# Third projection moved into the first mix, two attention tiles turned by the DMA, and half a cast moved to GpSimd

### Which function is being tuned?

```python
# per batch
query, key = ctx @ Wq.T + bq, ctx @ Wk.T + bk        # 512 x 128 each
attention = softmax(query @ key.T)                   # 512 x 512
x = x + layernorm(x) @ attention.T
y = layernorm(x)
top2 = top_k(y @ W_gate.T, 2)                        # 8 experts
x = x + relu(y @ W_up.T) @ W_down.T + sum(softmax(top2)) * (y @ W_expert)
```

### What does the change do?

- Attention tiles 2 and 3 of the first batch are no longer transposed by TensorE. ScalarE and VectorE scale and split them into `attn`, and two DMA transposes, placed on the queue after the load of wup, turn them into `attnT`.
- The third batch's context is loaded before wup, and its projection (`project_third`) stands before `mix_first`, with buffers of its own for the result (`qk2_hi`, `qk2_lo`).
- `mix_first` finishes row tiles 0 and 1 first, in column quarters: the third quarter of both, then the fourth quarter of both; then tiles 2 and 3 as before.
- Three matmuls of the second batch's projection move in between the first energies.
- The cast of the second half of the first xT moves from ScalarE to GpSimd, and the second half of the expert weight's scaling from GpSimd to ScalarE.

```diff
@@ -48,6 +48,9 @@
...
         qk_lo = sb("qk_lo", [P, 2, L], PART)
+        qk2_hi = sb("qk2_hi", [P, 2, L], PART)
+        qk2_lo = sb("qk2_lo", [P, 2, L], PART)
@@ -192,6 +202,9 @@
...
+        def qk_of(b):
+            return (qk2_hi, qk2_lo) if b == 2 else (qk_hi, qk_lo)
         halves = (slice(0, KT // 2), slice(KT // 2, KT))
@@ -248,14 +261,18 @@
...
             sp.dma_start(wexpg[:], Wexpg).then_inc(wexp_in, 16)
+            load_ctx(2)
             sp.dma_start(wup[:], WupT).then_inc(wup_in, 16)
+            for m in (2, 3):
+                sp.wait_ge(attn0_split, m - 1)
+                sp.dma_start_transpose(attnT[:, :, m * P:(m + 1) * P], attn[:, m, :]).then_inc(attnT0_in[m - 2], 16)
             load_xT(1)
...
                 load_x(b + 1)
-                if b + 2 < B:
-                    load_ctx(b + 2)
+                if b == 1:
+                    load_ctx(3)
                 turn_attn(b + 1)
@@ -284,12 +301,15 @@
...
+            def second_high(w, c, i, first=False):
+                pe.matmul(proj_bank(1, i)[:], w[:, c, i, :], ctx_hi[1][:, c, :], start=first, stop=False)
             def project_second_high():
-                for c in range(CT):
-                    pe.wait_ge((ctx1a_hi_ready, ctx1b_hi_ready)[c], 1)
-                    for i in range(2):
-                        pe.matmul(proj_bank(1, i)[:], wqk_hi[:, c, i, :], ctx_hi[1][:, c, :], start=(c == 0), stop=False)
-                        pe.matmul(proj_bank(1, i)[:], wqk_lo[:, c, i, :], ctx_hi[1][:, c, :], start=False, stop=False)
+                second_high(wqk_lo, 0, 1)
+                pe.wait_ge(ctx1b_hi_ready, 1)
+                for i in range(2):
+                    second_high(wqk_hi, 1, i)
+                    second_high(wqk_lo, 1, i)
@@ -299,17 +319,29 @@
...
+            def project_third():
+                pe.wait_ge(ctx_hi_ready, 1)
+                for i in range(2):
+                    for c in range(CT):
+                        pe.matmul(proj_bank(2, i)[:], wqk_hi[:, c, i, :], ctx_hi[0][:, c, :], start=(c == 0), stop=False)
+                        pe.matmul(proj_bank(2, i)[:], wqk_lo[:, c, i, :], ctx_hi[0][:, c, :], start=False, stop=False)
+                pe.wait_ge(ctx_split, 2 * CT)
+                for i in range(2):
+                    for c in range(CT):
+                        mm = pe.matmul(proj_bank(2, i)[:], wqk_hi[:, c, i, :], ctx_lo[0][:, c, :],
+                                       start=False, stop=(c == CT - 1))
+                    mm.then_inc(proj_ready, 1)
             def energies(b, tiles):
-                pe.wait_ge(qk_split, b * 2)
+                pe.wait_ge(qk_split, 4 if b <= 2 else 6)
+                hi, lo = qk_of(b)
                 for m in tiles:
-                    if b == 1:
-                        pe.wait_ge(turned_split, KT)
-                    else:
+                    if b >= 2:
                         pe.wait_ge(out_ready, (b - 2) * LT + m + 1)
                     rows = slice(m * P, m * P + P)
-                    product(energy_bank(b, m)[:], lambda k: qk_hi[:, 0, rows], lambda k: qk_lo[:, 0, rows],
-                            lambda k: qk_hi[:, 1, :], lambda k: qk_lo[:, 1, :], 1).then_inc(energy_ready, 1)
+                    product(energy_bank(b, m)[:], lambda k: hi[:, 0, rows], lambda k: lo[:, 0, rows],
+                            lambda k: hi[:, 1, :], lambda k: lo[:, 1, :], 1).then_inc(energy_ready, 1)
@@ -353,6 +385,11 @@
...
                 high_part(0)
+                pe.wait_ge(ctx1a_hi_ready, 1)
+                second_high(wqk_hi, 0, 0, first=True)
+                second_high(wqk_lo, 0, 0)
+                second_high(wqk_hi, 0, 1, first=True)
                 pe.wait_ge(qk0_split, 2)
@@ -365,8 +402,6 @@
...
                 pe.wait_ge(attn_ready, m + 1)
-                if m >= 2:
-                    pe.wait_ge(turned_split, m - 1)
                 for k in range(KT):
@@ -383,9 +418,15 @@
...
-            def mix_first(tiles):
-                pe.wait_ge(turned_split, KT)
-                for t in tiles:
+            def mix_first():
+                pe.wait_ge(attnT0_in[0], 16)
+                for t in (0, 1):
+                    mix_product(t, slice(2 * P, 3 * P))
+                pe.wait_ge(attnT0_in[1], 16)
+                for t in (0, 1):
+                    mix_product(t, slice(3 * P, D)).then_inc(mix_ready, 1)
+                for t in (2, 3):
                     mix_product(t, slice(2 * P, D)).then_inc(mix_ready, 1)
@@ -476,31 +517,32 @@
...
-            pe.wait_ge(xT_hi_ready, 2)
+            def first_quarter(tiles, x, hl, first=False, last=False):
+                for t in tiles:
+                    for k in range(KT):
+                        pe.matmul(low(t)[:, 0:P], x[:, k, t * P:(t + 1) * P], attnT[:, hl * KT + k, 0:P],
+                                  start=(first and k == 0), stop=(last and k == KT - 1))
+            pe.wait_ge(xT_hi_ready, 1)
+            pe.wait_ge(xT0b_hi_ready, 1)
             pe.wait_ge(turned_hi_ready, 1)
-            for t in range(2):
-                for k in range(KT):
-                    pe.matmul(low(t)[:, 0:P], xT_hi[:, k, t * P:(t + 1) * P], attnT[:, k, 0:P], start=(k == 0), stop=False)
+            first_quarter((0, 1), xT_hi, 0, first=True)
             turn_first(1)
             pe.wait_ge(turned_split, 1)
-            for t in range(2):
-                for k in range(KT):
-                    pe.matmul(low(t)[:, 0:P], xT_hi[:, k, t * P:(t + 1) * P], attnT[:, KT + k, 0:P], start=False, stop=False)
+            first_quarter((0, 1), xT_hi, 1)
+            pe.wait_ge(exp_ready, 3)
+            first_quarter((2,), xT_hi, 0, first=True)
+            first_quarter((2,), xT_hi, 1)
             pe.wait_ge(xT_split, 2)
-            for t in range(2):
-                for k in range(KT):
-                    pe.matmul(low(t)[:, 0:P], xT_lo[:, k, t * P:(t + 1) * P], attnT[:, k, 0:P], start=False, stop=(k == KT - 1))
-            pe.wait_ge(exp_ready, 3)
-            mix_product(2, slice(0, P))
+            first_quarter((0, 1, 2), xT_lo, 0, last=True)
             pe.wait_ge(turned_split, 2)
...
             mix_product(1, slice(P, 2 * P))
-            turn_first(2)
-            turn_first(3)
             mix_product(2, slice(P, 2 * P))
...
             mix_product(3, slice(0, 2 * P))
-            mix_first((0, 1, 2, 3))
+            project_third()
+            mix_first()
             turn_y_first(0)
@@ -514,7 +556,8 @@
...
                 mix(b, (0, 1))
-                project(b + 1)
+                if b == 2:
+                    project(3)
                 mix(b, (2, 3))
@@ -550,10 +593,6 @@
...
-            def xT_first_high(n):
-                act.wait_ge((xT_in, xT0b_in)[n], 16)
-                nc.scalar.copy(xT_hi[:, halves[n], :], xT_sb[:, halves[n], :]).then_inc(xT_hi_ready, 1)
             def qk_high_first():
@@ -561,16 +600,19 @@
...
             def qk_high(b):
-                act.wait_ge(energy_ready, b * KT)
+                if b != 2:
+                    act.wait_ge(energy_ready, b * KT)
                 for i in range(2):
                     act.wait_ge(proj_ready, (b - 1) * 2 + i + 1)
-                    nc.scalar.activation(qk_hi[:, i, :], proj_bank(b, i)[:], ACT.Identity,
+                    nc.scalar.activation(qk_of(b)[0][:, i, :], proj_bank(b, i)[:], ACT.Identity,
                                          bias=bias_scaled[:, i:i + 1]).then_inc(qk_hi_ready, 1)
...
                 act.wait_ge(neg_max_ready, b * KT + m + 1)
-                if b == 1:
+                if b == 1 and m < 2:
                     act.wait_ge(turned_ready, m + 1)
+                elif b == 1:
+                    act.wait_ge(attn0_split, m - 1)
                 if b >= 2:
@@ -585,8 +627,14 @@
...
+            def attn_high_first(m):
+                act.wait_ge(row_scale0_ready, m - 1)
+                nc.scalar.mul(attn[:, m, 0:D], ex[:, m, :], row_scale[:, 0, m:m + 1]).then_inc(attn0_hi_ready, 1)
             def attn_high(b, m):
                 act.wait_ge(row_scale_ready, b)
+                if b == 1 and m >= 2:
+                    act.wait_ge(attnT0_in[m - 2], 16)
                 if b >= 2:
@@ -654,24 +702,25 @@
...
             nc.scalar.copy(ctx_hi[1][:, 1, :], ctx_sb[1][:, 1, :]).then_inc(ctx1b_hi_ready, 1)
-            xT_first_high(0)
+            act.wait_ge(xT_in, 16)
+            nc.scalar.copy(xT_hi[:, halves[0], :], xT_sb[:, halves[0], :]).then_inc(xT_hi_ready, 1)
             exps(0, 0)
-            xT_first_high(1)
             normalize_first(0)
...
             turned_high(1)
+            attn_high_first(2)
             exps(0, 3)
-            normalize_first(2)
-            normalize_first(3)
-            turned_high(2)
-            turned_high(3)
+            ctx_high(2)
+            attn_high_first(3)
             qk_high(1)
...
             weight_round(wexp_scaled, 2, wexp_hi[:, 1, :], wexp[:, 1, :], wexp_hi_ready)
```

(68 more changed lines are left out.)

### What does the profiler show before the change?

How to read it: one execution, slowest core, us unless ns; L and a number is a source line. 1 busy time by engine, 2 the same in 40 slices (tenths; PEclk the granted TensorE clock), 3 DMA queues, 4 the chain that set the end, 5 groups by cost and what they waited for, 6 DMA issues and landing times.

```text
span 202.3 us, 3071 instructions
## 1 busy us (share of the span) xinstructions
PE 197.8 (98%) x1140; PEld 98.5 (49%) x1140; DVE 129.3 (64%) x302; ACT 91.3 (45%) x153; POOL 64.1 (32%) x67
## 2 busy tenths in 40 slices
PE   7899999999999999999999999999999999999995
PEld 2359864444444444454444444454444444544444
DVE  2678899899722878678822588686854693136323
ACT  4688797699100445846400254757600541044000
POOL 1498898639920212000950123000640330000000
PEclk9999999999999999999999999999999999999999
DMA  6999203974252052892072122795002047100023
GB/s 223 335 428 407 118 5 60 303 178 86 81 230 104 0 103 56 256 264 54 2 259 104 52 52 57 151 257 113 3 24 80 17 88 178 33 0 0 3 104 104
DMA packets 32511, 25.12 MB, mean 124 GB/s; under 512 B 28016, under 2 KB 28400, under 8 KB 31216
## 3 DMA queue, kind: packets, MB, share of 16 engines
q1 hardware_dynamic: 32496, 24.93, 42.0%
HBM read 13.91 MB, written 4.19 MB: 89 GB/s over the span
## 4 chain that ended last, share of the span: by engine, by line
PE 87%; DVE 8%; DMA 2%; ACT 1%; issue 0%; SPq 0%; DVEq 0%; ACTq 0%
PE big L274 27%; PE big L276 27%; PE big L275 27%; DMA ctx_sb<-in_ctxT 2%; DVE wup_lo L812 1%; DVE row_max L735 1%; DVE stats L789 1%; DVE x L786 1%; PE big L371 1%; PE big L319 1%; DVE y_hl L800 1%; PE big L431 1%; DVE yT L806 1%; PE big L433 1%; PE big L349 1%; DVE qk_lo L722 1%
## 5 line engine op out<-in xcount | busy, mean ns | idle before, releaser
L598 ACT ACTIVATE x<-x,neg_mean 128x512 f32<-128x512 f32 x16 | 11.5, 720 | 56.7 <-DVE neg_mean L795 56.7
L974 POOL TENSOR_TENSOR rstd<-var,minus_half 128x1 f32<-128x1 f32 x16 | 11.7, 733 | 53.5 <-DVE neg_mean L795 53.4
L962 POOL TENSOR_TENSOR xT_lo<-xT_sb,xT_hi 128x1024 f16<-128x1024 f32 x8 | 16.9, 2133 | 35.2 <-ACT xT_hi L551 35.2
L856 DVE SCALAR_TENSOR_TENSOR base<-big,base 128x512 f32<-128x512 f32 (+2 forms) x18 | 11.4, 631 | 23.8 <-PE big L276 23.8
L275 PE MATMUL big<-attnT,xT_hi 128*128 128x512 f16 (+2 forms) x84 | 26.5, 323 | 0.0
L276 PE MATMUL big<-attnT,xT_lo 128*128 128x512 f16 (+2 forms) x84 | 26.5, 323 | 0.0
L274 PE MATMUL big<-attnT,xT_hi 128*128 128x512 f16 (+2 forms) x84 | 26.4, 323 | 0.0
L274 PE MATMUL big<-wdown_hi,hT_hi 128*128 128x512 f16 (+2 forms) x72 | 25.2, 355 | 0.0
L275 PE MATMUL big<-wdown_lo,hT_hi 128*128 128x512 f16 (+2 forms) x72 | 25.2, 355 | 0.0
L276 PE MATMUL big<-wdown_hi,hT_lo 128*128 128x512 f16 (+2 forms) x72 | 25.2, 355 | 0.0
L274 PE MATMUL big<-yT,wup_hi 128*128 128x512 f16 x64 | 24.3, 379 | 0.2 <-DVE wup_lo L812 0.2
(11 more groups left out here) (136 smaller groups left out, 345.2 us busy)
## 6 DMA issues: line engine op xcount, KB each, us to landing
x_sb<-in_x SPq DMA_DIRECT2D x4, 1024.0 KB, 5.5
out<-base SPq DMA_DIRECT2D x15, 256.0 KB, 2.4
xT_sb<-in_xT SPq DMA_DIRECT2D x3, 1024.0 KB, 4.7
ctx_sb<-in_ctxT SPq DMA_DIRECT2D x4, 512.0 KB, 5.6
wexpg<-in_Wexpg SPq DMA_DIRECT2D x1, 1040.0 KB, 11.9
xT_sb<-in_xT SPq DMA_DIRECT2D x2, 512.0 KB, 7.5
wup<-in_WupT SPq DMA_DIRECT2D x1, 1024.0 KB, 13.9
wdown<-in_WdownT SPq DMA_DIRECT2D x1, 1024.0 KB, 9.1
```

The source lines that it names most:

```text
L598: nc.scalar.activation(x2[:, t, :], x2[:, t, :], ACT.Identity, bias=neg_mean2[:, b, t:t + 1]).then_inc(x2_centred, 1)
L856: nc.vector.scalar_tensor_tensor(out=base[:, t, cols], in0=to[:, cols], scalar=1 / W_SCALE**2, in1=base[:, t, cols], op0=ALU.mult, op1=ALU ...
L962: nc.gpsimd.tensor_tensor(xT_lo[:, half, :], xT_sb[:, half, :], xT_hi[:, half, :], ALU.subtract).then_inc(xT_split, 1)
L974: nc.gpsimd.tensor_tensor(rstd2[:, b, t:t + 1], var2[:, b, t:t + 1], minus_half[:, 0:1], ALU.pow).then_inc(rstd2_ready, 1)
```

### How long did it take before?

| what | value |
|---|---|
| time, median of 3 | 204.66 us (204.44 to 204.66) |
| profiled execution: its time, its span | 204.49 us, 202.3 us |
| TensorE (PE) busy | 197.8 us, 98% of the span, 1140 matmuls |
| VectorE (DVE), ScalarE (ACT), GpSimd (POOL) busy | 129.3, 91.3, 64.1 us |
| wait of TensorE for wup_lo, at the first up product | 0.2 us |
| one fp16 matmul of 512, 256, 128 columns, start to next start | 0.22, 0.11, 0.06 us |
| cast of 128x512 on GpSimd (ctx_hi) | 0.61 us |
| xT_lo of the first batch on GpSimd, start and duration | 10.48 us, 4.22 us |
| load of wup, issue to landing | 13.9 us |

### Did it help?

The kernel needs nearly the same time, 0.33% less.

The changed kernel takes 204.11 us (median of 15 runs, 203.45 to 204.50) against 204.66 us before (15 runs on the same chip, 204.13 to 205.31). The ratio, estimated from all 30 runs, is 0.9967, 95% interval 0.9955 to 0.9979: 0.68 us faster, 0.43 to 0.92. (The two medians alone differ by 0.55 us.)

A forecast was written before the change was run, and what follows sets the result against it. The prediction took TensorE, busy 98% of the span, to bound the kernel where the change acts. Its terms, 0.6 - 0.1 + 0.88 - 0.65, gave about 0.7 us gained: 204.0 us, range 203.2 to 205.1.

The forecast's parts named there:

- The moved projection costs what it gives back: Third projection, moved from the second batch into the first mix: costs TensorE the time it gives back, counted as zero.
- its remark on the DMA: First mix: two DMA transposes land near 21 and 24 us; TensorE wants them near 22.5 and 23.9, after the projection.
- The matmuls in the hole: Between first energies: three second-projection matmuls fill a 0.49 us wait, gaining about 0.6 us; later xT_lo costs some 0.1 us.
- The transposes: Attention tiles 2 and 3, first batch: eight fp32 transposes leave TensorE, gaining 0.88 us.
- the step that took 0.65 us off the sum: First mix: a quarter of both first tiles precedes finishing tile 0, so tile 0 is ready 0.65 us later.
- The slower way: First mix: transposes queue behind wup, land 1.5 us later, TensorE idles, giving 205.4 us; chance of slower 0.15.

### Why was the prediction right?

The prediction was 204.0 us, about 0.7 us faster. Timed were 204.11 us and a gain of 0.68 us (0.43 to 0.92), and the trace gives 0.70 us from the first energy matmul to the end.

**The main cause.** Before the first row tile of the first mix (tile 0) is ready for VectorE, TensorE is rid of 1.40 us: 0.88 us of fp32 transposes that the DMA now makes, and 0.52 us of early waiting. Half of that is given back, since the new order of the mix announces tile 0 0.70 us later. The sum is 0.70 us. In the trace, the third quarter of tile 0 starts 14.36 us after the first energy matmul, of which 2.59 us are the moved projection. That leaves 11.77 us, against 13.17 us before: 1.40 us. From there the tile takes 2.01 us to its end, before 1.31 us.

**The moved projection costs what it gives back.** For TensorE this held. It is 2.59 us in the first mix, and the rest of the program, from the first up product, is shorter by 2.60 us. What the prediction said only in its remark on the DMA, that TensorE wants the transposed tiles after the projection, is the larger point: the projection is the cover for the transposes. With it and the casts of its result put back into the second batch, and the rest as changed, TensorE waited 1.56 us for the first attention tile from the DMA, and the kernel took 205.64 us, 1.04 us more than the one before. Without that cover the change loses.

**The matmuls in the hole.** Three matmuls of the second projection went into TensorE's wait of 0.49 us between the first two energy matmuls. The prediction gave them 0.6 us, and counted 0.1 us as lost because xT_lo, the low part of the transposed x, which GpSimd makes after the moved cast, comes later. The sum of 0.5 us was close to the 0.52 us measured, the split was not, and that the two misses cancel is luck. The first transpose came 0.54 us sooner, not 0.6, because it then waits for the normalization: that ends at 13.10 us, and the transpose starts at 13.25, 0.11 us after its turn in TensorE's order (13.14). And xT_lo cost nothing in the changed kernel: GpSimd's cast took 1.03 us instead of about 1.2, xT_lo was done at 16.31 us, and TensorE came to it at 16.56 us. Only in one other execution (that of the kernel with two groups of mix matmuls swapped), where half of xT landed late, did it cost 0.15 us. That the cast had to leave ScalarE as well is seen in a trace: with the cast alone put back on ScalarE, TensorE waited 0.41 us for the normalization, and the end was 0.46 us later. The timed runs of that kernel (0.49 us faster than before, 0.18 to 0.78) do not separate it from the whole change.

**The transposes.** The eight fp32 transposes of attention tiles 2 and 3 were counted at 0.88 us. From tile 0's second column quarter to its third, TensorE took 4.21 us before (17.13 to 21.34) and takes 3.33 us now (17.24 to 23.16, less the 2.59 us of the projection): 0.88 us.

**The first row tile sets the end, not TensorE's work.** This was the step that took 0.65 us off the sum, and it measured 0.70 us. The test was a swap of two groups of matmuls, which changes no work and announces the first tile 0.67 us later. TensorE's waits for y and wup_lo then grew to 0.93 and 0.27 us, the first up product came 0.80 us later (0.15 us of that from the late xT), and the kernel took 204.48 us, within 0.1 us of the one before. Whoever had counted TensorE's time alone would have forecast a gain of 1.4 us.

The prediction put the whole of this on the order of the mix. The trace shows a second holder that it left out: VectorE makes two more parts of qk_lo, for the moved projection, ahead of the first residual. They end at 25.06 us, and VectorE waits only 0.31 us for tile 0. So with VectorE's order as it is, an earlier tile 0 could win back about 0.3 of the 0.70 us and not more. That is read from the trace; no run tried it. With the projection and these casts in the second batch again, VectorE waited 0.91 us for tile 0.

**The DMA.** The two DMA transposes were forecast to land near 21 and 24 us, and TensorE to want them near 22.5 and 23.9. Issued at 17.9 and 20.2 us, the transposes took 3.2 to 3.6 us, so they were there by 21.5 and 23.8 us; TensorE came at 23.16 and 24.50 us. The slower way (a landing 1.5 us late behind the load of wup) did not come about. In two other executions one of the two transposes did take 4.3 and 4.4 us to land.

**What stays open.** The early part of the change is the three matmuls, the cast on GpSimd and the order of the first column quarter; the late part is the DMA transposes, the moved projection and the order of the mix. How the 0.70 us divide between the early part (0.53 us in its own trace) and the late part (0.17 us as the remainder) rests on the traces. Timed alone they gave 0.23 us (-0.12 to 0.57) and 0.37 us (0.12 to 0.63), which agrees with that split and also with an even one. In the trace of the late part alone nothing was gained from the first energy matmul to the end (191.71 us against 191.67); there half of xT landed late, and the first transpose started 0.21 us behind its turn. The earlier load of the third context and the expert weight's scaling on ScalarE were not tried alone; in the changed kernel TensorE has no listed wait for either.

### What carries over to other kernels?

Before a transpose is handed to the DMA, look for independent work of the length of the landing that TensorE can do in front of the first use; here the 2.59 us projection decided between 0.68 us faster and 1.04 us slower. When an order of work is changed to wait for late data, look at when the first result leaves, and what its reader has to do before it, not only at the sum of the work: here the first row tile took 0.70 us longer to leave, and that took half of the 1.40 us saved. And when a hole of an engine is filled, look for the next thing that engine would then wait for, and move that too.

### What did the runs show of the hardware?

At the start of a run TensorE went at half pace for a time that differed between executions of nearly the same instructions. Ten matmuls on zeros come first, most of them 0.43 us from start to start; then in six of the seven traces the first matmuls of the projection stepped by 0.22 us, and in the profiled execution of the changed kernel three of them stepped by 0.43, 0.43 and 0.39 us. The ten took 3.76 to 4.45 us in all, so the faster pace set in at different times, and it was latest in that execution. That is a start of the energies at 8.80 us instead of 8.04 to 8.18, as much as the whole change gains. The granted clock reads 1.00 in that stretch in all traces, so the steps show it and the column does not. The Trainium skill (TensorE: Matmul & The Clock Gate, section "Wait — 56ns, not 53.3ns?") gives 426.7 ns and 215.7 ns from start to start for 512 columns at the two levels of 1.2 and 2.4 GHz; the steps measured here, 0.43 and 0.22 us, agree. The Trainium skill (TensorE: Matmul & The Clock Gate, section "What's actually happening") also says that the number of slow matmuls at the start varies from run to run, which agrees with three in one trace and none of the projection's in six.

A load's landing varied too. In the trace of the late part alone, ScalarE waited 0.66 us for the first half of xT, in that of the swapped mix order 0.24 us, and in the five others not at all. Both effects lie ahead of the first transpose, and kernels whose times scatter over 1 us (204.13 to 205.31 us before) are better compared from a milestone behind them, as the first energy matmul is for the first of the two.
